# Flamingo layer pair, last stage: gated values ahead of gathered rows, two silus ahead of the norm, row transposes one up product later, final sums amid the score maximum

**Profiler page.** How to read it: one execution, slowest core, us unless ns; L and a number is a source line. 1 busy time by engine, 2 the same in 40 slices (tenths; PEclk the granted TensorE clock), 3 DMA queues, 4 the chain that set the end, 5 groups by cost and what they waited for, 6 DMA issues and landing times.

```text
span 596.5 us, 12928 instructions
## 1 busy us (share of the span) xinstructions
PE 565.3 (95%) x3956; PEld 467.8 (78%) x3956; DVE 454.9 (76%) x1246; ACT 376.5 (63%) x729; POOL 255.8 (43%) x285
## 2 busy tenths in 40 slices
PE   7889999999998999999999999989889999999997
PEld 6788899987888999999999988877545655655654
DVE  5988888887655777788797863768888898868755
ACT  5576778775544777776787653445765775775633
POOL 4445656564550235543353346666635542310100
PEclk9899999999999999999999999999999999999999
DMA  7335654452258778887987817462112421100000
GB/s 219 102 107 178 212 178 149 157 191 92 98 186 269 264 260 275 295 256 250 326 249 248 256 66 284 145 218 71 54 35 78 161 63 44 64 2 35 36 37 35
DMA packets 46006, 93.15 MB, mean 156 GB/s; under 512 B 6687, under 2 KB 15979, under 8 KB 45683
## 3 DMA queue, kind: packets, MB, share of 16 engines
q1 hardware_dynamic: 37868, 74.34, 37.0%
q0 software_dynamic: 7344, 17.97, 10.0%
q10 hardware_dynamic: 726, 0.02, 0.1%
HBM read 61.32 MB, written 32.17 MB: 157 GB/s over the span
## 4 chain that ended last, share of the span: by engine, by line
PE 62%; DVE 18%; issue 6%; ACT 6%; POOL 4%; DMA 2%; SPq 1%; ACTq 0%; DVEq 0%; POOLq 0%
PE bank L1331 13%; PE bank L1332 12%; PE bank L1333 12%; PE bank L1832 6%; PE bank L1853 3%; DVE st L2408 3%; PE bank L1854 2%; POOL yr L729 2%; DVE xa L2399 2%; DVE g3l L2485 2%; PE bank L1300 2%; DVE sl L2480 2%; PE bank L1317 2%; DMA wraw<-in_wexp 1%; PE bank L1675 1%
## 5 line engine op out<-in xcount | busy, mean ns | idle before, releaser
L681 POOL TENSOR_TENSOR yg<-yg,b 128x512 f32<-128x512 f32 x31 | 46.5, 1500 | 88.0 <-ACT yg L821 88.0
L628 POOL DMA_INDIRECT rows_by_expert<-n,pos x64 | 64.3, 1004 | 45.9 <-DVE pos L2136 23.0
L729 POOL DMA_INDIRECT yr<-expert_out,out_row x64 | 64.8, 1013 | 31.6 <-issue 18.4
L1331 PE MATMUL bank<-xTh,wph 128*128 128x256 f32 x248 | 72.3, 291 | 2.6 <-DVE wpl L2301 1.3
L1832 PE MATMUL bank<-m4Th,wint 128*128 128x512 f16 x192 | 69.0, 380 | 4.5 <-DVE sl L2480 2.5
L1333 PE MATMUL bank<-xTh,wpl 128*128 128x256 f32 x248 | 70.1, 283 | 0.0
L1332 PE MATMUL bank<-xTl,wph 128*128 128x256 f32 x248 | 70.1, 282 | 0.0
L1832 PE MATMUL bank<-m4Tl,wint 128*128 128x512 f16 x192 | 68.8, 379 | 0.0
L2301 DVE TENSOR_TENSOR wpl<-wraw,wph 128x1024 fp32r<-128x1024 f32 x40 | 49.0, 1225 | 18.2 <-ACT wph L821 17.9
L821 ACT ACTIVATE wph<-wraw 128x1024 fp32r<-128x1024 f32 x40 | 42.4, 1059 | 21.6 <-DMA wraw<-in_wexp 13.7
L2480 DVE SCALAR_TENSOR_TENSOR sl<-bank,sl 128x512 f32<-128x512 f32 x48 | 33.1, 689 | 22.5 <-ACT sl L1136 22.4
(11 more groups left out here) (352 smaller groups left out, 1753.4 us busy)
## 6 DMA issues: line engine op xcount, KB each, us to landing
wraw<-in_wexp SPq DMA_DIRECT2D x40, 512.0 KB, 4.2
xg<-rows_by_expert SPq DMA_DIRECT2D x31, 256.0 KB, 4.0
expert_out<-yg SPq DMA_DIRECT2D x31, 256.0 KB, 2.9
x_shared<-x SPq DMA_DIRECT2D x8, 512.0 KB, 2.8
xa<-x_shared SPq DMA_DIRECT2D x4, 1024.0 KB, 7.3
out<-ost SPq DMA_DIRECT2D x8, 512.0 KB, 3.0
xin<-in_x SPq DMA_DIRECT2D x7, 512.0 KB, 4.2
stage<-in_wexp SPq DMA_DIRECT2D x8, 256.0 KB, 4.0
```

What stands on the lines that cost most here:

```text
L628: pool.indirect_dma_start(out=xs, out_offset=bass.IndirectOffsetOnAxis(ap=pos[p][:, k, j:j + 1], axis=0), in_=n2[p][:, j, :], in_offset=No ...
L681: pool.tensor_tensor(yg[u % 3], yg[u % 3], b2[:, bass.ds(e, 1), :].broadcast_to([P, 2, D]), ALU.add)\
L729: pool.indirect_dma_start(out=yr[:, c, k, j, :], out_offset=None, in_=ys, in_offset=bass.IndirectOffsetOnAxis(ap=out_row[:, b * GB + c, k, ...
L1331: mm(o, ah, bh, start=first, stop=False)
```

**Old kernel.**

- time, median of 3 runs: 697.95 us
- times of the three: 697.95, 1119.42, 600.85 us
- profiled execution: 598.53 us, span 596.5 us
- PE busy: 565.3 us (95%)
- DVE busy: 454.9 us (76%)
- ACT busy: 376.5 us (63%)
- POOL busy: 255.8 us (43%)
- granted TensorE clock, mean: 0.997

**Computes.**

```python
x = x + tanh(g_xattn[0]) * xattn0(layernorm(x), ctx, ctx, mask)
x = x + tanh(g_ffn[0]) * moe(layernorm(x), ...)     # 8 experts, top 2, and a shared expert
x = x + tanh(g_xattn[1]) * xattn1(layernorm(x), ctx, ctx, ...)
x = x + tanh(g_ffn[1]) * ffn1(layernorm(x), ...)

# xattn1: softmax over the queries (axis 1)
scores = einsum('bqd,bkd->bqk', q, k) / sqrt(16)
attn = softmax(scores, axis=1)
ctx = einsum('bqk,bkd->bqd', attn, v)
return tile(ctx, (1, 1, 16)) @ Wo + bo

# ffn1: hidden size 768, int weights times 1/127
h = silu(x @ wg.T) * (x @ wu.T)
return h @ wd.T
```

**Patch.** All of it is order: the same instructions on the same data.

- ScalarE: `silu3` of slices 0 and 1 stand ahead of the first half of `norm3(u)`, and `high3` of slice 0 stands behind it.
- TensorE: `up3` of slice 3 stands ahead of the two halves of `t3(u)`.
- VectorE, start of a batch: `hidden3` of slice 1 stands ahead of the second gathered rows of group u+1. From batch 1 on, the first gathered rows of u+1, which stood at the end of the batch before, stand around `hidden3` of slice 1.
- VectorE, middle: the score maximum is cut in `score_tops` (two reductions) and `score_max` (the small rest), and the first half of `final` stands between them.

```diff
--- before.py
+++ after.py
@@ -1203,14 +1203,14 @@
                 if b == 0:
                     norm4(1, second)
                 silu3(b, 0, 0)
-                if nxt:
-                    norm3(u, first)
                 if b == 0:
                     copy_n4(1, (0,))
-                high3(b, 0, 0)
+                silu3(b, 0, 1)
                 if b == 0:
                     copy_n4(1, (1,))
-                silu3(b, 0, 1)
+                if nxt:
+                    norm3(u, first)
+                high3(b, 0, 0)
                 if nxt:
                     norm3(u, second)
                 silu3(b, 0, 2)
@@ -1888,11 +1888,11 @@
                     t4(1)
                 up3(b, 0, 1)
                 up3(b, 0, 2)
+                up3(b, 0, 3)
                 if nxt:
                     t3(u, (0,))
                 if nxt:
                     t3(u, (1,))
-                up3(b, 0, 3)
                 up3(b, 0, 4)
                 if nxt:
                     scores3(b + 1, (0,))
@@ -2425,13 +2425,16 @@
                 stt(nb3[which][:, r_], mv3[which][:, r_, 0], -1.0, rs3[which][:, r_], ALU.mult, ALU.mult)\
                     .then_inc(sem(f"shift{which}"), 1)
 
-            def score_max(b):
-
-                if b == 0:
-                    dve.wait_ge(sem("l1_back"), 64)
+            def score_tops(b):
+
                 for c in range(GB):
                     dve.wait_ge(sem("s3_done"), GB * b + c + 1)
                     dve.tensor_reduce(smax2[:, c:c + 1], bank[0:KV, 4 + c, :], AX.X, ALU.max).then_inc(sem("smax_step"), 1)
+
+            def score_max(b):
+
+                if b == 0:
+                    dve.wait_ge(sem("l1_back"), 64)
                 dve.wait_ge(sem("smax_step"), 5 * b + 2)
                 tt(smax, smax2[:, 0:1], smax2[:, 1:2], ALU.max).then_inc(sem("smax_step"), 1)
                 dve.wait_ge(sem("smax_step"), 5 * b + 3)
@@ -2559,6 +2562,7 @@
             late_low(2, 1)
             x2(2, (0,), first)
             x2(2, (0,), second)
+            score_tops(0)
             score_max(0)
             x2(2, (1,), first)
             x2(2, (1,), second)
@@ -2596,17 +2600,17 @@
                 hidden3(b, 0, 0)
                 if b == 0:
                     n4_low(1, (0,))
-                if b == 0:
-                    x2(3, (1,), first)
+                if nxt and b:
+                    x2(u + 1, (0,), first)
                 if b == 0:
                     n4_low(1, (1,))
+                hidden3(b, 0, 1)
                 if nxt and b:
+                    x2(u + 1, (0,), second)
+                if nxt:
                     x2(u + 1, (1,), first)
-                if b == 0:
-                    x2(3, (1,), second)
-                if nxt and b:
+                if nxt:
                     x2(u + 1, (1,), second)
-                hidden3(b, 0, 1)
                 if nxt:
                     stats3(u + 1, first)
                 if nxt:
@@ -2636,8 +2640,10 @@
                 if more:
                     stats3(u + GB, second)
                 if nxt:
+                    score_tops(b + 1)
+                final(b * GB, (0,))
+                if nxt:
                     score_max(b + 1)
-                final(b * GB, (0,))
                 final(b * GB, (1,))
                 if nxt:
                     scaled_values(b + 1)
@@ -2685,12 +2691,8 @@
                 final(b * GB + 1, (1,))
                 if nxt:
                     n4_low(u + 1, (0,))
-                if more:
-                    x2(u + GB + 1, (0,), first)
                 if nxt:
                     n4_low(u + 1, (1,))
-                if more:
-                    x2(u + GB + 1, (0,), second)
 
 
 # ---- launch: one core ----
```

More of the change, by code:

```diff
@@ L1205, in _ @@
                 silu3(b, 0, 0)
+                if b == 0:
+                    copy_n4(1, (0,))
+                silu3(b, 0, 1)
+                if b == 0:
+                    copy_n4(1, (1,))
                 if nxt:
                     norm3(u, first)
-                if b == 0:
-                    copy_n4(1, (0,))
                 high3(b, 0, 0)
-                if b == 0:
-                    copy_n4(1, (1,))
-                silu3(b, 0, 1)
                 if nxt:
@@ L2426, in shift3 @@
                     .then_inc(sem(f"shift{which}"), 1)
+            def score_tops(b):
+                for c in range(GB):
+                    dve.wait_ge(sem("s3_done"), GB * b + c + 1)
+                    dve.tensor_reduce(smax2[:, c:c + 1], bank[0:KV, 4 + c, :], AX.X, ALU.max).then_inc(sem("smax_step"), 1)
             def score_max(b):
@@ L2431, in score_max @@
                     dve.wait_ge(sem("l1_back"), 64)
-                for c in range(GB):
-                    dve.wait_ge(sem("s3_done"), GB * b + c + 1)
-                    dve.tensor_reduce(smax2[:, c:c + 1], bank[0:KV, 4 + c, :], AX.X, ALU.max).then_inc(sem("smax_step"), 1)
                 dve.wait_ge(sem("smax_step"), 5 * b + 2)
```

**Forecast.** TensorE was taken to bound the last stage, VectorE close behind. Gains of 0 to 0.5 us a batch at its start and 1.2 us in the middle made 1 to 3 us, from 598.5 to about 596.5; predicted 598 us, range 592.5 to 606.

**Outcome.** The kernel needs nearly the same time, 0.46% more.

The changed kernel is slightly slower: 603.15 us against 600.24 us, medians of 34 runs each, ratio 1.0046 with a 95% interval of 1.0031 to 1.0060. By the ratio that is 2.8 us. (The 697.95 us given above was the median of three runs, two of which lay far above all later ones.) The profiled execution took 602.4 us, its span 600.4 us against 596.5 us.

The account below looks back on a forecast made before the run.

Parts of the forecast that it names:

- the start of a batch: Last stage, batch start: TensorE's 2.5 and 1.3 us waits mostly return ahead of slice 4's up product; gain 0 to 0.5 us a batch.
- the strongest way to the other side: Crowded VectorE delays slice 2's gated value by more than TensorE's waits shrink, about 1 us a batch, giving 602 us.
- The transposes one product later: Start of a batch on TensorE: row transposes, one product later, find their rows normed, removing waits of 1.3 us.
- The final sum (`final`) ahead of the rest of the score maximum: Middle of a batch: final sum and TensorE start 0.65 us earlier, exponentials later; perhaps 0.4 us a batch stays, 1.2 in all.

**Why the prediction was wrong.**

The prediction was a small gain, 598 us from about 598.5 to 600, with range 592.5 to 606. The changed kernel took 603.15 us where the kernel before took 600.24 us: inside the range, and on the other side.

The step that failed is the one on the start of a batch. It said that the sums of the gathered rows (`x2`), moved there from the end of the batch before, would bring most of the old waits back as one ahead of the up product (`up3`) of slice 4, and counted a gain of 0 to 0.5 us a batch. In batches 1 and 2 the two waits that went away were 0.81 us ahead of the up product of slice 2 and 0.67 us ahead of the row transposes (`t3`), 1.48 us together, and the new one was 2.23 us. That VectorE would delay the gated value (`hidden3`) of slice 2 by more than the waits shrink stood in the prediction as the strongest way to the other side, at 1 us a batch.

The main cause is that two pieces of work were put ahead of values that TensorE waits for, early in a batch, where VectorE is full: the row sums in batches 1 and 2, and in batch 0 a copy on ScalarE that now stands behind a waiting silu. With both places put back as before and all else of the change kept, the ratio is 0.9978 (0.9948 to 1.0008) against 1.0035 (1.0010 to 1.0059) for the whole change on the same chip; what is then left of the change can't be told from none. In both profiles of the changed kernel a fall of TensorE's clock added to it.

- **Gathered rows at the start of batches 1 and 2, 0.8 us each.** The mechanism was right and its cost was put too low. The gated value of slice 2 began 9.43 us behind the first up product in place of 8.76 us, and the up product of slice 4 waited 2.23 us. With only these sums put back at the end of the batch before, the two batches took 44.06 and 44.08 us in place of 44.9. Against 44.64 and 44.47 us before, the rows' 0.8 us outweigh the 0.4 to 0.6 us that the rest of the change gains. With these sums put back alone the timed ratio was 1.0030 (1.0008 to 1.0051), which does not show the gain by itself; it rests on the lengths of the batches in the profiles and on the run with both places put back.
- **A copy behind a silu in batch 0, 1.2 us.** The prediction didn't look at batch 0 by itself. There the second transposed copy on ScalarE (`copy_n4`) was put behind a silu that waits for the second up product, while the gathered rows that used to fill VectorE's time were put behind the gated value. VectorE idled 1.52 us. With that one copy ahead of the silu again, batch 0 took 47.59 us in place of 48.75 us (47.78 us before), and the ratio was 1.0009 (0.9986 to 1.0032).
- **The clock of TensorE, 1.7 us where it falls.** The prediction took a wait to cost what it lasts. It had seen that the waits would gather ahead of slice 4, and not that two waits of 0.8 and 0.7 us would become one of 2.23 us. In both profiles of the changed kernel the granted clock went to 0.50, the level of 1.2 GHz, behind that stretch in batch 1, and batch 1 took 46.55 and 46.56 us; batch 2, with the same wait and no fall, took 44.89 and 44.87 us. Behind the fall matmuls of 512 columns followed each other by 0.43 us, and by 0.22 us ahead of it. The Trainium skill, "TensorE: Matmul & The Clock Gate", "What's actually happening", says that "the default state is throttled, and activity releases the throttle". The trace agrees in that the clock fell behind an idle stretch and came back while TensorE was busy; it does not show that the stretch alone brings the fall. With the copy of batch 0 put back alone, both stretches of 2.23 us stayed and the clock did not fall, so two of six such stretches had a fall behind them. With 1.56 us of the stretch filled by matmuls that nobody reads, or with the transposes put back so that it was split in 1.44 and 0.57 us, there was no fall in the one profile of each, and the batches took 44.85 to 44.88 us. The filler lowered the ratio by only 0.0006 (1.0029 against 1.0035), inside both intervals. A mean granted clock of 0.996 or more was found in 8 of 12 executions with the filler and in 4 of 12 without it on the same chip, but also in only 3 of 12 with the row sums put back, where no idle stretch is over 1.57 us. So the cost of a fall is measured, that the long stretch brings it is likely and not shown, and its share in the 2.8 us is open.
- **The transposes one product later: right that they no longer wait, 1.3 us, and worth nothing.** With them put back, batches 1 and 2 took 44.85 and 44.88 us, the same as with them late and no fall. TensorE waited for VectorE's gated value either way.
- **The final sum (`final`) ahead of the rest of the score maximum: right in its terms.** The prediction gave it 0.65 us a batch at TensorE, of which 0.4 us would stay, since the exponentials start later. The wait on the final sums, 0.84, 0.65 and 0.48 us in batches 0 to 2, is gone. The exponentials start 0.60 us behind the first up product of the second group in place of 0.70 us ahead of it, and the second half of a batch, from that product on, takes 21.47 to 21.49 us in place of 21.18: 0.3 us are given back, with every variant of the change. This part was not run alone. With the row sums put back, the first halves of batches 1 and 2 took 22.60 and 22.61 us, 0.9 and 0.7 us less than before, and that gain is of the final sum and of the earlier gated values together.

The sum by the two first profiles: 0.97 us in batch 0, 0.25 and 0.42 us in batches 1 and 2 without the clock, and 1.66 us for the fall, 3.3 us in all. Of the 1.64 us without the clock, 0.9 us lie in the second halves. The first halves of batches 1 and 2 alone came out even (23.39 and 23.40 us without a fall against 23.46 and 23.30 us before), since what the final sums gained there went into the longer wait ahead of slice 4. At a clock of 0.996 and more the median spans differ by 1.2 to 1.5 us (599.1 and 599.3 against 597.9 and 597.8, with four executions of the changed kernel in each), an estimate of the part of the orders alone. What stays open is why the clock fell in batch 1 and not in batch 2 of both profiles, and in neither batch with the copy put back, behind waits of equal length.

**What to carry to other kernels.**

Work moved off the end of one batch must be charged to the place where it lands: follow the second engine of the chain from there to the next value that TensorE waits for, and do it for the first batch by itself, since its extra steps fill other gaps. In an engine's in-order list, what stands behind an instruction that waits for TensorE waits as well, and here one copy of 0.6 us held back VectorE for 1.5 us. And when a reorder turns two short idle stretches of TensorE into one of over 2 us, look at the granted clock behind it before the waits are summed: where it fell here, it cost 1.7 us more than the wait.

**What the runs showed of the hardware.**

- Behind an idle stretch of 2.23 us of TensorE the granted clock fell from 1.00 to 0.50 in batch 1 of both profiles of the changed kernel. Behind four other stretches of that length it did not: batch 2 of the same profiles, and both batches with the copy put back. Stretches of 1.44 to 1.92 us were followed by no fall in this stage in any of the nine profiles. The falls came 0.8 and 0.4 us after TensorE had started again, not in the idle time.
- Times of one kernel spread by more than this change moves them, and the clock goes with much of it: for the kernel before on one of the two chips, executions at 0.996 and more had a median span of 597.8 us, those at 0.994 one of 600.6 us. It is not all of it: four executions with seven fillers at a mean clock of 1.000 had spans of 598.0 to 600.1 us. In the three profiles with a further fall ahead of the stage it came between 185 and 206 us, in code that all these kernels share.
- A float32 matmul of 128 columns by the identity was two records and 0.22 us, where a transpose of the same size was one record and 0.11 us (14 matmuls were 28 records and 3.1 us; eight transposes were eight records).
